# VectorE's large operations take one of their inputs from PSUM instead of SBUF

**Profile.** The page is one execution under the profiler, slowest core; times in us unless marked ns, Lnnn a source line. Parts: engine busy times, 40 slices in busy tenths (PEclk is TensorE's granted clock), DMA queues, the critical chain, the costliest instruction groups (busy, mean ns, idle before and its releaser), DMA issues. The chain is left out here.

```text
span 23665.3 us, 278070 instructions
## 1 busy us (share of the span) xinstructions
PE 12777.5 (54%) x63839; PEld 11466.1 (48%) x63840; DVE 13599.1 (57%) x34964; ACT 2155.3 (9%) x5199; POOL 17026.7 (72%) x16546
## 2 busy tenths in 40 slices
PE   2222666677655555666633333334655699983332
PEld 2222666677654444666533323334654697442222
DVE  8886777677766665444422222223666654238887
ACT  0000111111110000000000000000212122210000
POOL 5776777577767777777377767775777677747777
PEclk7665666555567776555555555555556555555555
DMA  5001100011111111111100020002111212667777
GB/s 182 3 3 63 57 14 14 14 41 41 41 44 47 47 47 40 37 37 37 18 13 13 12 14 13 12 12 14 29 29 29 28 29 83 190 197 225 227 227 206
DMA packets 905954, 1436.39 MB, mean 61 GB/s; under 512 B 415170, under 2 KB 604057, under 8 KB 879758
## 3 DMA queue, kind: packets, MB, share of 16 engines
q0 software_dynamic: 608256, 803.77, 15.0%
q1 hardware_dynamic: 297511, 630.68, 8.7%
HBM read 854.70 MB, written 586.40 MB: 61 GB/s over the span
## 5 line engine op out<-in xcount | busy, mean ns | idle before, releaser
L1733 POOL DMA_INDIRECT sum_rows<-corners,cells x1664 | 1898.0, 1141 | 734.1 <-issue 460.0
L887 POOL DMA_INDIRECT cheb11p_rows<-table,cheb11p_at x1664 | 1657.4, 996 | 860.6 <-issue 491.4
L2254 POOL DMA_INDIRECT msgs<-msg_out,msg_at x1632 | 1806.2, 1107 | 591.5 <-issue 515.6
L1700 POOL DMA_INDIRECT cell_s<-hold x1664 | 1717.7, 1032 | 645.4 <-issue 550.3
L2069 POOL DMA_INDIRECT cells<-toc_pay,toc_at x1664 | 1639.4, 985 | 664.5 <-issue 522.4
L809 POOL DMA_INDIRECT rec_d<-wide,recs x1664 | 1722.8, 1035 | 546.7 <-issue 514.4
L887 POOL DMA_INDIRECT cheb02p_rows<-table,cheb02p_at x1664 | 1691.4, 1016 | 575.4 <-issue 502.4
L887 POOL DMA_INDIRECT cheb12p_rows<-table,cheb12p_at x1664 | 1657.8, 996 | 584.5 <-issue 493.2
L1251 POOL DMA_INDIRECT att_rows<-table_fst,att_at x1664 | 1630.7, 980 | 510.7 <-issue 507.0
L584 POOL DMA_INDIRECT rec_s<-scats_rec,scats_at x1568 | 1586.0, 1011 | 522.4 <-issue 494.4
L1810 PE MATMUL sum_sums<-acc 128*125 128x32 f32 x3328 | 737.2, 396 | 1715.9 <-issue 1185.8
(11 more groups left out here) (441 smaller groups left out, 33294.6 us busy)
## 6 DMA issues: line engine op xcount, KB each, us to landing
corners<-wide SPq DMA_DIRECT2D x200, 1050.0 KB
cells<-fill_fill SPq DMA_DIRECT2D x96, 578.0 KB
msg_pay<-cells SPq DMA_DIRECT2D x204, 272.0 KB, 2.8
msgs<-fill_fill SPq DMA_DIRECT2D x208, 256.0 KB
cheb02p_msg_rows<-msgs SPq DMA_DIRECT2D x208, 256.0 KB, 2.7
rec_d<-fill_fill SPq DMA_DIRECT2D x104, 304.0 KB
toc_raw<-rec_d SPq DMA_DIRECT2D x104, 304.0 KB
fse<-att_rows SPq DMA_DIRECT2D x208, 144.0 KB, 1.8
```

What stands on the lines that cost most here:

```text
L887: pool.indirect_dma_start(rows[b][:, c, :], None, table[:, :], bass.IndirectOffsetOnAxis(ap=at[b][:, c:c + 1], axis=0)).then_inc(got[b], 16)
L1700: pool.indirect_dma_start(table[:, :], bass.IndirectOffsetOnAxis(ap=rows(j), axis=0), cells(j), None, bounds_check=P * NC - 1, oob_is_err= ...
L1733: pool.indirect_dma_start(rows[b][:, c, 0:W], None, corners[:, :], bass.IndirectOffsetOnAxis(ap=cells[:, j, 0:1].bitcast(I32), axis=0)).th ...
L2254: pool.indirect_dma_start(msgs[:, :], bass.IndirectOffsetOnAxis(ap=at[b][:, c:c + 1], axis=0), out[b][:, c, :], None, bounds_check=P * NC - 1,
```

**Old kernel.**

- Time, median of 3: 23649.29 us (23648.51 to 23660.73)
- The profiled execution's own time: 23667.1 us
- Its span: 23665.3 us
- GpSimd busy: 17026.7 us (72%)
- VectorE busy: 13599.1 us (57%)
- TensorE busy: 12777.5 us (54%)
- DMA: 61 GB/s over the span

**Computes.**

```python
def prop(h):                       # four times (one of them folds away)
    return norm * segment_sum((h * norm)[src], dst, num_segments=n)

# GATv2: logits from fs[src] + fd[dst], softmax over the edges of a dst, weighted sum of fs[src]
e = leaky_relu(fs[src] + fd[dst], 0.2)
ex = exp(logits - m[dst]); rst = segment_sum(a[:, :, None] * fs[src], dst, num_segments=n)

def spline_conv(x, row, col, basis, idx, W, b):        # three times, K = 125, 8 corners per edge
    z = einsum('ni,kio->nko', x, W).reshape(N * K, Fout)
    msg = einsum('es,eso->eo', basis, z[col[:, None] * K + idx])
    out = segment_sum(msg, row, num_segments=N)
    return out / maximum(deg, 1.0)[:, None] + b
```

**Modification.**

`lend_iota` copies the iota row to PSUM once for a stage, and the one-hots of propagations, source sums, scores, attention sums and spline sum read it there. Ranks' `same`, three basis parts and `h01`, the spline weights, and the messages' `fac` and `o2` move to PSUM. The messages also work in place in TensorE's product banks (`pp`): `high` takes the role of `v2`, the operations are split into the two halves of a group, and `used`, which lets TensorE write the banks again, is counted after the last multiplication instead of the first ones. To make room, the corner table's `pt` shares a bank with the attention sums. Branches for another shape (S == 4) and the unused `src_sums` go.

```diff
+def lend_iota(nc, g, ph, block, more=0):
+    numbers, numbered = ph.ps("numbers", [P, P + more]), ph.sem("numbered")
+    @block.vector
+    def _(dve):
+        nc.vector.tensor_copy(numbers[:, 0:P], g.iota[:, :]).then_inc(numbered, 1)
+        dve.wait_ge(numbered, 1)
+    return numbers
...
# propagate; the same in the scores, attention sums, spline sums and source sums
-   nc.vector.tensor_tensor(oh[b][:, :, :], bc(g.iota[:, 0:LO], 1, [P, GRP, LO]),
+   nc.vector.tensor_tensor(oh[b][:, :, :], bc(numbers[:, 0:LO], 1, [P, GRP, LO]),
...
# Ranks (scats, toc)
-        self.same = ph.sb("rk_same", [P, K, LOT, LOT])
+        self.same = same                                  # a PSUM tile
...
# Basis (scatd); small is a part of a PSUM tile
-        self.pos, self.cell, self.frac, self.rest = (ph.sb(n, [P, 2 * GRP, 3]) for n in ("pos", "cell", "frac", "rest"))
+        self.pos = ph.sb("pos", [P, 2 * GRP, 3])
+        self.cell, self.frac, self.rest = (small[:, k * lot:(k + 1) * lot]... for k in range(3))
-        self.h01 = ph.sb("h01", [P, GRP, KS, KS])
+        self.h01 = small[:, 3 * lot:3 * lot + GRP * KS * KS].rearrange("p (c a k) -> p c a k", a=KS, k=KS)
...
# spline_sums
-        pairs, weights = ph.sb("pairs", ...), ph.sb("weights", [P, DEEP * GRP, 2, 2, 2])
+        pairs = ph.sb("pairs", [P, DEEP * GRP, 2, 2])
+            weights = numbers[:, P:P + DEEP * GRP * 8].rearrange("p (j k c s) -> p j k c s", k=2, c=2, s=2)
...
# cell_messages (with S == 2 put in)
-        fac = ph.sb("fac", [P, GRP, S])
+        fac = ph.ps("fac", [P, GRP, S])
-        o2 = ph.sb("o2", [P, GRP, FO])
+        o2 = ph.ps("o2", [P, GRP, FO])
...
                     for k in range(2):
-                        nc.vector.tensor_tensor(v[:, cs, :], pp[k][:, :, 0:Q // 2], bc(r[:, cs, 1], 2, part), ALU.mult)
-                        nc.vector.tensor_tensor(v2[:, cs, :], pp[k][:, :, Q // 2:Q], bc(f[:, cs, 1], 2, part),
-                                                ALU.mult).then_inc(used, 1)
-                    dve.wait_ge(used, 2 * n + 2)
-                    steps(nc.vector.tensor_tensor(v[:, :, :], v[:, :, :], v2[:, :, :], ALU.add))
-                    wait(dve, sent[b % 2], uses)
-                    nc.vector.tensor_tensor(o[:, :, :], v[:, :, 0:FO], bc(r[:, :, 2], 2, full), ALU.mult)
-                    steps(nc.vector.tensor_tensor(o2[:, :, :], v[:, :, FO:2 * FO], bc(f[:, :, 2], 2, full), ALU.mult))
+                        nc.vector.tensor_tensor(v[:, cs, :], low, bc(r[:, cs, 1], 2, part), ALU.mult)
+                        last = nc.vector.tensor_tensor(high, high, bc(f[:, cs, 1], 2, part), ALU.mult)
+                    steps(last)
+                    for k in range(2):
+                        last = nc.vector.tensor_tensor(high, v[:, k * half:(k + 1) * half, :], high, ALU.add)
+                    steps(last)
+                    wait(dve, sent[b % 2], uses)
+                    for k in range(2):
+                        nc.vector.tensor_tensor(o[:, cs, :], high[:, :, 0:FO], bc(r[:, cs, 2], 2, full), ALU.mult)
+                        nc.vector.tensor_tensor(o2[:, cs, :], high[:, :, FO:2 * FO], bc(f[:, cs, 2], 2, full),
+                                                ALU.mult).then_inc(used, 1)
+                    dve.wait_ge(used, 2 * n + 2)
                     steps(nc.vector.tensor_tensor(o[:, :, :], o[:, :, :], o2[:, :, :], ALU.add))
```

More of the change, by code:

```diff
@@ L318, with __init__ @@
     SMALL = 12
-    def __init__(self, nc, g, ph, keys, buckets, chunks, start, iota, K):
+    def __init__(self, nc, g, ph, keys, buckets, chunks, start, iota, K, same):
         self.nc, self.g, self.keys, self.B, self.chunks, self.start, self.iota, self.K = (
@@ L345, in rows @@
         nc.vector.tensor_tensor(self.start, self.seen[b][:, 1, :, :], self.start, ALU.add).then_inc(self.base_read, 1)
-        steps(nc.vector.tensor_tensor(self.same[:, :, :, :], bc(keys, 2, near), bc(keys, 3, near), ALU.is_equal))
+        steps(nc.vector.tensor_tensor(self.same, bc(keys, 2, near), bc(keys, 3, near), ALU.is_equal))
         dve.wait_ge(self.base_read, n + 1)
@@ L349, in rows @@
                                       bc(base, 2, [P, K, LOT, B]), ALU.mult))
-        steps(nc.vector.tensor_tensor(self.same[:, :, :, :], self.same[:, :, :, :],
+        steps(nc.vector.tensor_tensor(self.same, self.same,
                                       bc(self.g.before[:, :, :], 1, near), ALU.mult))
         nc.vector.tensor_scalar(self.pad[:, :, :], keys, 0.0, BIG, ALU.is_lt, ALU.mult)
-        steps(nc.vector.tensor_reduce(self.run[:, :, :], self.same[:, :, :, :], AX, ALU.add))
+        steps(nc.vector.tensor_reduce(self.run[:, :, :], self.same, AX, ALU.add))
         steps(nc.vector.tensor_reduce(self.pos[:, :, :], self.picked[:, :, :, :], AX, ALU.add))
@@ L485, in scatter_to_src @@
     stretches = list(zip(edges_of, edges_of[1:]))
-    ranks = Ranks(nc, g, ph, lambda n, b: e.tile[:, :, bass.ds(n * LOT, LOT)], NT, NC, starts, iota, 2)
+    same = ph.ps("same", [P, 2, LOT, LOT])
+    ranks = Ranks(nc, g, ph, lambda n, b: e.tile[:, :, bass.ds(n * LOT, LOT)], NT, NC, starts, iota, 2,
+                  same[:, :, :, :])
     lo_hots = [ph.sb(f"lo_hots{b}", [P, LOT, LO], BF16) for b in range(2)]
@@ L619, with __init__ @@
     PAIR = HATS + 2 * BUILD
-    def __init__(self, nc, g, ph, rec, tmap, acc, iota):
+    def __init__(self, nc, g, ph, rec, tmap, acc, iota, small):
         self.iota = iota
@@ L625, in __init__ @@
         self.k5 = ph.sb("k5", [P, 2, KS])
-        self.pos, self.cell, self.frac, self.rest = (ph.sb(n, [P, 2 * GRP, 3]) for n in ("pos", "cell", "frac", "rest"))
+        self.pos = ph.sb("pos", [P, 2 * GRP, 3])
+        lot = 2 * GRP * 3
+        self.cell, self.frac, self.rest = (small[:, k * lot:(k + 1) * lot].rearrange("p (c d) -> p c d", d=3)
+                                           for k in range(3))
         self.left, self.hat = (ph.sb(n, [P, 2 * GRP * 3, KS]) for n in ("left", "hat"))
-        self.h01 = ph.sb("h01", [P, GRP, KS, KS])
+        self.h01 = small[:, 3 * lot:3 * lot + GRP * KS * KS].rearrange("p (c a k) -> p c a k", a=KS, k=KS)
         self.bas = [ph.sb(f"bas{b}", [P, GRP, K3 + 1]) for b in range(2)]
@@ L854, in propagate @@
         with nc.Block() as block:
+            numbers = lend_iota(nc, g, ph, block)
+            if src:
+                src.numbers = numbers
             @block.sync
@@ L1276, in hot @@
                     wait(dve, turned, n - 1)
-                    nc.vector.tensor_tensor(oh[b % 2][:, :, :], bc(g.iota[:, 0:LO], 1, [P, GRP, LO]),
+                    nc.vector.tensor_tensor(oh[b % 2][:, :, :], bc(numbers[:, 0:LO], 1, [P, GRP, LO]),
                                             bc(rec[:, bass.ds(n * GRP, GRP), DLO], 2, [P, GRP, LO]),
@@ L1400, in attention_sums @@
     pm = [pms[:, b, :, :] for b in range(2)]
-    sums = [ph.ps(f"sums{b}", [LO, GRP, W]) for b in range(2)]
+    banks = [ph.ps(f"sums{b}", [P, GRP, W]) for b in range(2)]
+    sums = [bank[0:LO, :, :] for bank in banks]
+    numbers = lend_iota(nc, g, ph, block)
     oh_ready, turned, kept, m_ready, less, exped, msg_ready, mm_done, added, steps_s, steps_a = (
@@ L1549, in _ @@
         total(groups - 1, DEEP - 1)
-    return [half_bank[:, :, :].rearrange("p c f -> p (c f)") for half_bank in pt]
+    return ([half_bank[:, :, :].rearrange("p c f -> p (c f)") for half_bank in pt],
+            banks[0][:, :, :].rearrange("p c f -> p (c f)")[:, 0:LO])
 def attention_end(nc, g, ph, block, acc, bias, x, den, one):
@@ L1592, in _, with corner_table @@
         nc.scalar.activation(var, var, ACT.Sqrt).then_inc(rooted, 1)
-def corner_table(nc, g, ph, block, h, w, F, ring, normed, lent, free, to):
+def corner_table(nc, g, ph, block, h, w, F, ring, normed, lent, pt, free, to):
     CUT = 13
@@ L1600, in corner_table @@
     hT = [free.take([P, LO]) for b in range(2)]
-    pt = ph.ps("pt", [P, LO])
     widths = (CUT, SQ - CUT)
@@ L1616, in _ @@
             if t % QUAD == 0:
-                nc.tensor.transpose(pt[:, :], h[:, t * F:(t + QUAD) * F], g.ident[0:LO, 0:LO]).then_inc(turned, 1)
+                nc.tensor.transpose(pt, h[:, t * F:(t + QUAD) * F], g.ident[0:LO, 0:LO]).then_inc(turned, 1)
                 pe.wait_ge(kept, t // QUAD + 1)
@@ L1651, in _ @@
                 act.wait_ge(turned, t // QUAD + 1)
-                nc.scalar.copy(hT[t // QUAD % 2][:, :], pt[:, :]).then_inc(kept, 1)
+                nc.scalar.copy(hT[t // QUAD % 2][:, :], pt).then_inc(kept, 1)
             for k, (a, half, r) in enumerate(act_slabs):
@@ L1713, in spline_sums @@
         sides = ph.sb("sides", [P, DEEP * GRP, 3, 2])
-        pairs, weights = ph.sb("pairs", [P, DEEP * GRP, 2, 2]), ph.sb("weights", [P, DEEP * GRP, 2, 2, 2])
+        pairs = ph.sb("pairs", [P, DEEP * GRP, 2, 2])
         steps_w = ph.sem("steps_w")
@@ L1723, in spline_sums @@
         with nc.Block() as block:
+            numbers = lend_iota(nc, g, ph, block, DEEP * GRP * 8)
```

(60 more changed lines are left out.)

8 lines of the change are left out of this document (removed).

**After the run.** The edit saved 2.9% of the run time.

The changed kernel took 22955.46 us, the median of four runs (22953.46 to 22959.03), against 23648.9 us before (the median with a fourth run, taken beside it): 693 us less, a ratio of 0.9705 with a 95% interval of 0.9694 to 0.9717. The forecast was 23030 us, with a range of 22870 to 23250 us.

The account below looks back on a forecast made before the run. The kernel was taken as bound almost everywhere by GpSimd issuing indirect DMAs back to back, held off by VectorE's large operations with two SBUF inputs. Terms of 620 us off 23649 us gave 23030 us, range 22870 to 23250 us.

Parts of the forecast that it names:

- The propagations: Stages cheb11p, cheb12p and cheb02p: mean issues fall to the undisturbed 945 ns, counted as 270 us gained.
- Scatter to destination: Scatter to destination: 1035 ns issues against some 960 ns are 125 us; a product staying in SBUF leaves 90 us.
- Scores, scatter by source and scatter to cells: These three stages: shorter GpSimd issues were to give 70 us together.
- The messages: Messages stage: issue excess of 207 us, counted as 150 us because TensorE's product and some VectorE work become serial.
- The spline sum: Spline sum: bound by VectorE, which waits only 60.9 us for rows, so 40 us gained.
- Attention sums and corner table: Attention sums and corner table: bound by TensorE, so nothing gained.
- The strongest way to the other side: One SBUF input already holds GpSimd off, messages' serial chain adds 0.6 us a group: 23770 us; slower given 0.03.

**Why the prediction was right, and where its terms were off.**

The main cause is shown: an indirect DMA that GpSimd issues is held while VectorE runs operations with both inputs in SBUF, and GpSimd sets the time of most stages. The changed kernel took 22955.46 us; with the iota row of the one-hots put back in SBUF it took 23266.59 us, and with the messages' operands and the spline weights put back instead 23254.03 us. With the iota row alone put back, the propagation cheb11p went from 2115.9 to 2201.5 us (2199.6 before the change) and its mean issue from 946 to 996 ns. A further comparison of 1190 ns a group cost 2.3 us when fed from PSUM and 164.4 us when fed from SBUF. The Trainium skill, "SBUF — State Buffer", section "Who interferes with whom", says that a VectorE instruction with two SBUF inputs contends with a GpSimd instruction that reads SBUF, since its second input comes through a read interface that they share; the traces agree: the held issue ends 0.8 us after VectorE's operation does, whether that is a copy of 0.66 us, a comparison of 1.19 us or two of them in a row (2.31 us). The same section of the Trainium skill infers that a `tensor_tensor` does not stall the generation of a DMA's descriptors; here an issue of 0.94 us took 1.97 us beside two of them, and the measurement decides.

Not every stage was put back by a run. The three scatter stages, which gained 118 us together, are explained by the same cause only by their issues: in the scatter to destination the mean fell from 1035 to 982 ns.

Point by point:

- The propagations were to gain 270 us, from each mean issue's excess over the undisturbed 945 ns. They gained 272.5 us (104.7, 83.7 and 84.1). The mechanism is right, because GpSimd waits for little else there. The excesses as worked out, 85, 85 and 118 us, add up to 288 us, though, and no reason was given for counting 270; in cheb02p 13 us of the excess came back as other waits of GpSimd (575.4 to 588.2 us).
- Scatter to destination was to gain 90 of 125 us, since one product stays in SBUF. It gained 82.8 us, but by two errors that cancel. The 125 us took 960 ns for an undisturbed issue, and an undisturbed scatter takes 979 ns (the median, before and after), which leaves 93 us. And the large product of basis parts did get an input in PSUM; only two smaller ones, of 200 and 240 elements (378 and 408 ns), kept both in SBUF, and the mean issue fell to 982 ns, so they kept almost nothing back. The size was luck.
- Scores, scatter by source and scatter to cells were to give 70 us together: 46.0, 29.9 and 5.7 us, which is 81.6.
- The messages were to gain 150 us and not their full excess of 207 us, as TensorE's product and VectorE become serial. They gained 207.6 us, so this term was mis-sized by 58 us. The chain did form (TensorE's products wait 851.8 us for VectorE's last multiplication, where they waited 20.2 us before), but it fits: VectorE still waits 267.9 us for sent DMAs, 1.3 us in each of 204 groups, so it finishes ahead of GpSimd. A near-tie between two chains was priced as a loss; it was none. With the same order of operations but operands in SBUF the stage took 2371.7 us, so the placement is worth 257.5 us and the new order, by itself, costs 49.9 us.
- The spline sum was to gain 40 us, as VectorE sets its time and waits only 60.9 us for rows. It gained 109.3 us from its first issue to its last. 14 us of that are no gain, since GpSimd finished that much further ahead of VectorE (34.1 us instead of 19.8) and the rest behind it grew by as much; VectorE's weighing went from 2410.8 to 2315.3 us, 95.5 us less. The bound was the right one: afterwards GpSimd waits 241.6 us for VectorE. But the term was mis-sized. VectorE's wait for rows went away almost wholly, from 60.9 to 2.2 us, which is 59 us; its own work, taken as fixed, got shorter too: the 3328 weighing operations from 692.2 to 674.2 us, 18 us, and the two small operations that prepare the weights from 29.1 to 21.9 us, 7 us; idle time before the additions gives 6 us, and some 6 us were not traced. The two placements don't add up one by one: with only the one-hot in SBUF the stage was 2.9 us longer than in the changed kernel, with only the weights 22 us, with both (before the change) 109 us. This fits a reading in which either alone is mostly absorbed by the slack that GpSimd has against VectorE (it still waits 108.0 and 113.9 us for it) and the two together use most of it up (46.6 us).
- Attention sums and corner table, bound by TensorE, were to gain nothing. They got 22.4 us longer, and with the iota row back in SBUF 24.0 us shorter again, so the PSUM row is the cause. Its size varies: in the two runs with extra work in the propagations, where this stage is as in the changed kernel, it took 2503.8 and 2503.0 us, only 8 to 10 us more than with the row in SBUF (2495.4 and 2493.8). The trace shows where: TensorE's weight loads there wait for VectorE 65 times in 1000 us, for 15.2 us in all, with the row in PSUM (49 or 50 times, 9.0 and 9.5 us, in those two runs), against 6 times for 1.5 us before and not at all among the waits listed with the row back in SBUF. Why VectorE comes later, with operations of the same 1191 ns, stays open.
- The strongest way to the other side was that one SBUF input already holds GpSimd off. It holds for none of the comparisons, since with one input in PSUM the issues keep their 0.94 us, but it does hold for a copy within SBUF: one a group cost 73.8 us.

The waits in 1000 us of the attention sums in the changed kernel (engine, what it waited for, us in total, times, longest):

```profile
PEld att_sums L1559 <- DVE hold L1496: 15.2, 65, 0.4
PEld att_sums L1559 <- issue: 14.6, 45, 0.5
```

and in the kernel with the row in SBUF:

```profile
PEld att_sums L1561 <- issue: 10.2, 46, 0.2
```

By stages the gain is 111 us above the 620 us forecast: 58 us in the messages, 69 us in the spline sum, 7 us in the other terms together, and 22 us the other way in the attention sums. The 14 us of the spline sum that are no gain, 5 us in the gaps between stages and the 18 us by which the profiled execution before was slower than its median take 37 us of that off again, and so the median is 22955 us where 23030 us was forecast.

**What to carry to other kernels.**

Where GpSimd issues DMAs back to back, compare the mean issue with the undisturbed one of its kind in each stage (here 945 ns for a gather and 979 ns for a scatter): the excess times the count is what VectorE's operations beside it cost, as long as nothing else comes close behind GpSimd. For operations with two inputs it is removed by having one of them in PSUM, without making VectorE's work shorter or less. Before counting on it, look for stages bound by another engine, where the same placement gives little or costs a little, and count fast copies within SBUF among the operations that hold GpSimd off.

**What the runs showed of the hardware that was not expected.**

- A copy of 1000 fp32 elements within SBUF, 689 ns, holds an issue off like a comparison with two SBUF inputs: one for each group cost 73.8 us in 208 groups. The Trainium skill, "SBUF — State Buffer", section "Who interferes with whom", says that copies can enter a mode with two ports in which the one of VectorE and GpSimd that issues first fully blocks the other, and that a reduction never contends. The traces agree for the held issue and for the reduction: in the spline sum before the change an issue of 0.95 us begins and ends beside a reduction of 3.59 us. They don't show VectorE blocked in turn: none of the 208 copies took more than 872 ns (median 672), less than one issue of 945 ns.
- Short operations hold an issue as well when they follow each other. In the same place eleven weighing operations of 128 elements, both inputs in SBUF, made an issue take 2.12 us, and it ends 0.81 us after the last of them:

```profile
22299.91 2.31 DVE L1770 TENSOR_TENSOR sum_prod<-sum_rows,sum_weights 128x128 f32<-128x128 f32 x11
22300.91 2.12 POOL L1733 DMA_INDIRECT sum_rows<-corners,cells  x1 [0.30 <-DVE sum_prod L1770]
22302.25 3.59 DVE L1776 TENSOR_REDUCE acc<-sum_prod 128x256 f32<-128x2048 f32 x1
22303.34 0.95 POOL L1733 DMA_INDIRECT sum_rows<-corners,cells  x1 [0.30 <-issue]
```

- An output in PSUM does not lift the hold of two SBUF inputs (41.5 us for 416 half-size comparisons).
- Where the hold falls decides its price: a comparison of 1.19 us caught one issue for 0.52 us and another for 0.98 us, and two in a row, 2.31 us together, caught one for 1.03 us.
- The 3328 weighing operations of 128 elements kept VectorE busy for 674.2 and 675.6 us in the two kernels with the weights in PSUM, and for 692.2 and 691.8 us in the two with the weights in SBUF.
